# Edge counts from two short one-hots, and GpSimd's gather loop unrolled over fixed index columns

## The diff under test

Two parts. The count of a tile is taken from an outer product: a source number is split into its low seven bits and the block above them, and the block is joined with the place in the destination window to one number (0 to 639, or none if the edge lies outside the window). The one-hot of the low bits (128 columns) is multiplied with the one-hot of the joined number (640 columns), and the total still comes from the block of ones. Both one-hots and the split tables lie in the array of the old source one-hot. And GpSimd's loop over the 9 rounds is written out, so that every gather takes its index column from the resident array at a fixed place; the copies, their semaphore and the branch on the last round go.

```diff
+        src_low, src_pair = (half_parts[:, i * SRC:(i + 1) * SRC].bitcast(f32) for i in range(2))
+        low_hot = half_parts[:, 2 * SRC:2 * SRC + 2 * LOW].rearrange("p (a n) -> p a n", a=2)
+        pair_hot = half_parts[:, 2 * SRC + 2 * LOW:2 * (SRC + LOW + NB * WIN)].rearrange("p (a n) -> p a n", a=2)
...
-        idx = sb("idx", [P, Q, S * TPG], i32)
...
-                    with pool.Fori(0, NIT) as it:
-                        n = pool.snap(layer * (K * NIT) + k * NIT + it)
-                        uses = Uses(pool, n)
+                    for it in range(NIT):
+                        uses = Uses(pool, layer * (K * NIT) + k * NIT + it)
                         for u in range(U):
+                            g = it * U + u
                             uses.wait(msg_done, u - S)
-                            if u % S == 0:
-                                pool.tensor_copy(idx[:, u // S, :], src_all[:, bass.ds(it * (U * TPG) + u * TPG, S * TPG)]
-                                                 ).then_inc(idx_set, 1)
-                                pool.wait_ge(idx_set, n * Q + (u // S + 1))
                             pool.sem_inc(gate, 1)
-                            def gather_tiles(tiles):
-                                for t in tiles:
-                                    pool.indirect_dma_start(
-                                        out=rows[:, u % S, t * F:(t + 1) * F], out_offset=None, in_=table_d[half][:, :],
-                                        in_offset=bass.IndirectOffsetOnAxis(ap=idx[:, u // S, u % S * TPG + t:u % S * TPG + t + 1], axis=0),
-                                    ).then_inc(rows_in[u % S], 16)
...
+                            for t in range(TPG if g < NG - 1 else LAST_TILES):
+                                pool.indirect_dma_start(
+                                    out=rows[:, u % S, t * F:(t + 1) * F], out_offset=None, in_=table_d[half][:, :],
+                                    in_offset=bass.IndirectOffsetOnAxis(ap=src_all[:, g * TPG + t:g * TPG + t + 1], axis=0),
+                                ).then_inc(rows_in[u % S], 16)
...
-                for b in range(NB + 1):
-                    src_side = src_hot[:, q % 2, b * P:(b + 1) * P] if b < NB else ones_mat[:, :]
-                    mm = pe.matmul(ps_c[:, b * WIN:(b + 1) * WIN], src_side, dst_hot[:, j % 2, t, :],
-                                   start=(t == 0 and b % (512 // WIN) == 0), stop=(t == TPG - 1),
-                                   skip_group_check=True)
-                mm.then_inc(tile_counted[t], 1)
+                for first in range(0, NB * WIN, 512):
+                    end = min(first + 512, NB * WIN)
+                    pe.matmul(ps_c[:, first:end], low_hot[:, q % 2, :], pair_hot[:, q % 2, first:end],
+                              start=(t == 0), stop=(t == TPG - 1), skip_group_check=True)
+                pe.matmul(ps_c[:, NB * WIN:(NB + 1) * WIN], ones_mat[:, :], dst_hot[:, j % 2, t, :],
+                          start=False, stop=(t == TPG - 1), skip_group_check=True).then_inc(tile_counted[t], 1)
...
+            dve.tensor_scalar(src_part, src_all[:, :], LOW - 1, None, ALU.bitwise_and).then_inc(src_split, 1)
...
+            dve.tensor_scalar(src_pair, src_part, float(WIN), 1.0, ALU.mult, ALU.add).then_inc(src_split, 1)
+            dve.wait_ge(src_split, 4)
...
-                dve.tensor_copy(src_count[:, :], src_all[:, bass.ds(b * BT, BT)]).then_inc(count_slices, 1)
-                dve.wait_ge(count_slices, n * 2 + 2)
+                dve.tensor_copy(low_count[:, :], src_low[:, bass.ds(b * BT, BT)]).then_inc(count_slices, 1)
+                dve.tensor_copy(pair_count[:, :], src_pair[:, bass.ds(b * BT, BT)]).then_inc(count_slices, 1)
...
+                dve.tensor_scalar(rel_in, rel_count[:, :], win_now[:, 0:1], None, ALU.subtract).then_inc(count_slices, 1)
...
+                dve.tensor_tensor(pair_count[:, :], pair_count[:, :], inside, ALU.mult).then_inc(count_slices, 1)
+                dve.wait_ge(count_slices, n * 8 + 8)
...
-                dve.tensor_scalar(src_hot[:, q % 2, :], iota[:, :], src_count[:, q:q + 1], None, ALU.is_equal
-                                  ).then_inc(tile_hot[q % TPG], 1)
+                dve.tensor_scalar(low_hot[:, q % 2, :], iota[:, 0:LOW], low_count[:, q:q + 1], None, ALU.is_equal)
+                dve.tensor_scalar(pair_hot[:, q % 2, :], iota[:, 1:NB * WIN + 1], pair_count[:, q:q + 1], None,
+                                  ALU.is_equal).then_inc(tile_hot[q % TPG], 1)
```

More of the change, by code:

```diff
@@ L58 @@
 COUNT_MAX = 255
+LOW = P
 CUTOFF = 10.0
@@ L134, in gnn_program @@
         scratch = counts[:, :, :].rearrange("p b n -> p (b n)").bitcast(f32)
-        dst_i, _, len_raw, len_mask = (scratch[:, i * NG * TPG:(i + 1) * NG * TPG] for i in range(4))
-        dst_i = dst_i.bitcast(i32)
+        dst_i, src_part, len_raw, len_mask = (scratch[:, i * NG * TPG:(i + 1) * NG * TPG] for i in range(4))
+        dst_i, src_part = dst_i.bitcast(i32), src_part.bitcast(i32)
         ends, ends_all, span = (scratch[:, (4 * TPG + 2 * i) * NG:(4 * TPG + min(2 * i + 2, 5)) * NG] for i in range(3))
@@ L145, in gnn_program @@
         ends, ends_all = (t.rearrange("p (a g) -> p a g", a=2) for t in (ends, ends_all))
-        src_hot = sb("src_hot", [P, 2, NP], bf16)
+        hi_mid = sb("hi_mid", [P, 2, NP], bf16)
+        half_parts = hi_mid[:, :, :].rearrange("p a n -> p (a n)")
+        SRC = 2 * NG * TPG
+        src_low, src_pair = (half_parts[:, i * SRC:(i + 1) * SRC].bitcast(f32) for i in range(2))
+        low_hot = half_parts[:, 2 * SRC:2 * SRC + 2 * LOW].rearrange("p (a n) -> p a n", a=2)
+        pair_hot = half_parts[:, 2 * SRC + 2 * LOW:2 * (SRC + LOW + NB * WIN)].rearrange("p (a n) -> p a n", a=2)
         dst_hot = sb("dst_hot", [P, 2, TPG, WIN], bf16)
@@ L149, in gnn_program @@
         rel_count = sb("rel_count", [P, BT])
-        src_count = sb("src_count", [P, BT])
+        low_count = sb("low_count", [P, BT])
+        pair_count = sb("pair_count", [P, BT])
+        in_window = sb("in_window", [P, 3, BT])
         most_edges = sb("most_edges", [P, 1])
@@ L173, in gnn_program @@
         msg_flat = msg[:, :, :].rearrange("p b n -> p (b n)").bitcast(bf16)
-        hi, mid, lo = parts = [src_hot[:, 0, :], src_hot[:, 1, :], msg_flat[:, 0:NP]]
+        hi, mid, lo = parts = [hi_mid[:, 0, :], hi_mid[:, 1, :], msg_flat[:, 0:NP]]
         ps_h, ps_w, ps_a = (psum(name, 2) for name in ("ps_h", "ps_w", "ps_a"))
@@ L192, in gnn_program @@
         attr_in, rows_in = slot_sems("attr_in"), slot_sems("rows_in")
-        src_in, idx_set = sem("src_in"), sem("idx_set")
+        src_in, src_split = sem("src_in"), sem("src_split")
         mm1_done, log_done, ssp_done = (slot_sems(s) for s in ("mm1_", "log_", "ssp_"))
@@ L921, in _ @@
             dve.wait_ge(src_in, 16)
+            dve.tensor_scalar(src_part, src_all[:, :], LOW - 1, None, ALU.bitwise_and).then_inc(src_split, 1)
+            dve.wait_ge(src_split, 1)
+            dve.tensor_copy(src_low, src_part).then_inc(src_split, 1)
+            dve.wait_ge(src_split, 2)
+            dve.tensor_scalar(src_part, src_all[:, :], LOW.bit_length() - 1, None, ALU.arith_shift_right
+                              ).then_inc(src_split, 1)
+            dve.wait_ge(src_split, 3)
+            dve.tensor_scalar(src_pair, src_part, float(WIN), 1.0, ALU.mult, ALU.add).then_inc(src_split, 1)
+            dve.wait_ge(src_split, 4)
             dve.wait_ge(plan_in, 16)
@@ L994, in count_slices_now @@
             def count_slices_now(b, n):
+                rel_in, below, inside = (in_window[:, j, :] for j in range(3))
                 dve.tensor_copy(rel_count[:, :], rel[:, bass.ds(b * BT, BT)]).then_inc(count_slices, 1)
-                dve.tensor_copy(src_count[:, :], src_all[:, bass.ds(b * BT, BT)]).then_inc(count_slices, 1)
-                dve.wait_ge(count_slices, n * 2 + 2)
+                dve.tensor_copy(low_count[:, :], src_low[:, bass.ds(b * BT, BT)]).then_inc(count_slices, 1)
+                dve.tensor_copy(pair_count[:, :], src_pair[:, bass.ds(b * BT, BT)]).then_inc(count_slices, 1)
+                dve.wait_ge(count_slices, n * 8 + 3)
+                dve.tensor_scalar(rel_in, rel_count[:, :], win_now[:, 0:1], None, ALU.subtract).then_inc(count_slices, 1)
+                dve.wait_ge(count_slices, n * 8 + 4)
+                dve.tensor_scalar(below, rel_in, float(WIN), None, ALU.is_lt).then_inc(count_slices, 1)
+                dve.tensor_tensor(pair_count[:, :], pair_count[:, :], rel_in, ALU.add).then_inc(count_slices, 1)
+                dve.wait_ge(count_slices, n * 8 + 6)
+                dve.scalar_tensor_tensor(out=inside, in0=rel_in, scalar=0.0, in1=below, op0=ALU.is_ge, op1=ALU.mult
+                                         ).then_inc(count_slices, 1)
+                dve.wait_ge(count_slices, n * 8 + 7)
+                dve.tensor_tensor(pair_count[:, :], pair_count[:, :], inside, ALU.mult).then_inc(count_slices, 1)
```

(1 more changed line is left out.)

## The computation

```python
edge_index = jnp.stack([src, dst])
# first network, six layers
C = 0.5 * (jnp.cos(edge_length * PI / CUTOFF) + 1.0)
C = C * (edge_length <= CUTOFF) * (edge_length >= 0.0)
for l in range(L):                       # L = 6
    W = ssp(edge_attr @ mlp_w1[l] + mlp_b1[l]) @ mlp_w2[l] + mlp_b2[l]
    W = W * C[:, None]
    xf = h @ conv_w1[l]
    msg = xf[src] * W
    agg = jax.ops.segment_sum(msg, dst, num_segments=N)
    x2 = agg @ conv_w2[l] + conv_b2[l]
    h = h + (ssp(x2) @ lin_w[l] + lin_b[l])
x = _layernorm(x + h)
# second network, three layers
for l in range(3):
    agg = jax.ops.segment_sum(h[src], dst, num_segments=n)
    z = (1.0 + eps[l]) * h + agg
    hid = jnp.maximum(z @ W1[l] + b1[l], 0.0)
    h = hid @ W2[l] + b2[l]
x = _layernorm(x + h)
```

## Baseline

| What | Value |
|---|---|
| median of three runs | 5601.67 us (5593.53 to 5605.16) |
| profiled execution | 5594.33 us, span 5592.5 us |
| mean granted TensorE clock | 0.753 of full speed |
| busy: TensorE, VectorE, ScalarE, GpSimd | 83%, 49%, 35%, 70% |
| the chain that ended last | GpSimd 65%, issue 27%, TensorE 5% |
| gathers (L369) | 3870, 3869.8 us, mean 1000 ns |
| source one-hot (L1006, VectorE) | 648, 565.7 us, mean 887 ns |
| count products (L447, TensorE) | 12960 and 648, 427.6 and 117.8 us |

### Its profile

The page is one execution under the profiler, slowest core; times in us unless marked ns, Lnnn a source line. Parts: engine busy times, 40 slices in busy tenths (PEclk is TensorE's granted clock), DMA queues, the critical chain, the costliest instruction groups (busy, mean ns, idle before and its releaser), DMA issues.

```text
span 5592.5 us, 99987 instructions
## 1 busy us (share of the span) xinstructions
PE 4617.2 (83%) x32816; PEld 3460.7 (62%) x32817; DVE 2747.9 (49%) x5400; ACT 1959.5 (35%) x3161; POOL 3915.4 (70%) x4045
## 2 busy tenths in 40 slices
PE   7887888888888888888888888788888788888798
PEld 5666666666666666666666666666666666666544
DVE  5545454454555445454444555445554545454512
ACT  4333333333333333333333333333333333333312
POOL 7777776777776777776777777677777677777500
PEclk8778777777777777777777777777777777776799
DMA  4333333333333333333333333333333333333200
GB/s 128 92 94 93 93 94 86 93 93 94 94 91 90 90 94 93 95 95 83 96 92 96 93 96 87 94 92 94 94 94 95 88 92 93 92 96 92 70 2 10
DMA packets 272982, 494.92 MB, mean 88 GB/s; under 512 B 78522, under 2 KB 101380, under 8 KB 272676
## 3 DMA queue, kind: packets, MB, share of 16 engines
q0 software_dynamic: 123840, 253.87, 17.5%
q1 hardware_dynamic: 127164, 228.89, 13.6%
q10 hardware_dynamic: 21928, 11.64, 0.7%
HBM read 483.64 MB, written 10.46 MB: 88 GB/s over the span
## 4 chain that ended last, share of the span: by engine, by line
POOL 65%; issue 27%; PE 5%; DVE 1%; DMA 1%; POOLq 1%; ACT 0%; ACTq 0%; SPq 0%; DVEq 0%
POOL rows L369 64%; PE ps_pair L607 3%; POOL idx L362 1%; PE ps_a L435 0%; PE ps_a L595 0%; DMA node_table<-ex 0%; DMA rows<-node_table,idx 0%; PE ps_w L587 0%; DVE xc L1167 0%; PE ps_h L580 0%; PE ps_w L529 0%; PE ps_pair L535 0%; PE ps_h L565 0%; POOLq L365 0%; POOLq L362 0%
## 5 line engine op out<-in xcount | busy, mean ns | idle before, releaser
L369 POOL DMA_INDIRECT rows<-node_table,idx x3870 | 3869.8, 1000 | 1261.4 <-issue 1130.0
L425 PEld LDWEIGHTS ps_w<-edge_w,hid 128*128 128x128 f32 x7776 | 1375.4, 261 | 1832.3 <-issue 1827.2
L425 PE MATMUL ps_w<-edge_w,hid 128*128 128x128 f32 x7776 | 1498.4, 355 | 888.9 <-ACT ps_w L727 887.0
L727 ACT COPY ps_w<-seed_rows 128x512 f32<-128x512 f32 x972 | 572.8, 589 | 2810.1 <-DVE msg L982 2810.1
L490 PE MATMUL ps_h<-attr_buf,edge_w 112*128 112x512 f32 x1944 | 1479.9, 854 | 13.5 <-DVE hid L1069 13.5
L1069 DVE SCALAR_TENSOR_TENSOR hid<-xc,ps_h 128x512 f32<-128x512 f32 x972 | 668.1, 687 | 1352.7 <-ACT xc L750 1344.2
L435 PEld LDWEIGHTS ps_a<-onehot,msg 128*128 128x128 f32 x7776 | 1279.4, 249 | 9.1 <-DVE msg L982 7.7
L435 PE MATMUL ps_a<-onehot,msg 128*128 128x32 f32 x7776 | 1253.2, 314 | 7.4 <-DVE msg L982 7.1
L982 DVE TENSOR_TENSOR msg<-ps_w,rows 128x512 f32<-128x512 f32 x972 | 671.2, 690 | 877.2 <-DMA rows<-node_table,idx 875.1
L750 ACT ACTIVATE xc<-xc,half_col 128x512 f32<-128x512 f32 x972 | 701.5, 722 | 31.5
L748 ACT ACTIVATE xc<-ps_h 128x512 f32<-128x512 f32 x972 | 576.2, 593 | 312.1 <-PE ps_h L490 285.2
(11 more groups left out here) (129 smaller groups left out, 1073.6 us busy)
## 6 DMA issues: line engine op xcount, KB each, us to landing
attr_buf<-in_attr SPq DMA_DIRECT2D x972, 224.0 KB
rows<-node_table,idx POOLq DMA_INDIRECT x3870
node_table<-ex ACTq DMA_DIRECT2D x30, 256.0 KB, 2.4
hT<-in_xT SPq DMA_DIRECT2D x1, 1280.0 KB, 7.1
node_table<-rows ACTq DMA_DIRECT2D x5, 256.0 KB, 2.2
attr_buf<-in_xT SPq DMA_DIRECT2D x1, 1280.0 KB, 5.3
node_w<-in_node_w ACTq DMA_DIRECT2D x6, 193.0 KB, 3.2
out<-rows ACTq DMA_DIRECT2D x4, 256.0 KB
```

What stands on the lines that cost most here:

```text
L369: pool.indirect_dma_start(out=rows[:, u % S, t * F:(t + 1) * F], out_offset=None, in_=table_d[half][:, :], in_offset=bass.IndirectOffsetOn ...
L425: mm = pe.matmul(ps_w[u % 2][:, t * F:(t + 1) * F], hid[:, u % 3, t * P:(t + 1) * P], edge_w[:, EW_W2:EW_W2 + F], start=False, stop=(t == ...
L727: act.copy(ps_w[v % 2][:, :], seed_rows[:, :]).then_inc(seeded[v % S], 1)
```

## Measured

Run time went down by 5.4%.

The changed kernel took 5291.4 us (median of four runs, 5290.39 to 5295.35) beside 5597.6 us for the kernel before: a ratio of 0.9455, 95% interval 0.9438 to 0.9472. The profiled execution's span is 5293.5 us, 299 us less than before.

The account below looks back on a forecast made before the run. The prediction took GpSimd's gathers to bound the six edge layers. From 5602 us it took 116 us for index copies and 120 us for shorter gathers, giving about 5365 us, range 5285 to 5445 us.

Parts of the forecast that it names:

- What bounds the kernel, put down to GpSimd's gathers: Six edge layers: GpSimd's gathers follow at a fixed beat; VectorE's message product waits about 0.87 us per 512 edges for rows.
- The index copies, put at 116 us: GpSimd's path: 162 copies of 0.21 us and 131.4 us of gaps go, ordinary gaps stay: 34 + 131 - 49 = 116 us.
- the gap of 0.305 us between gathers stays: Between GpSimd's gathers: the 0.305 us gap stays, since index columns were already at fixed places inside a round.
- some 5.0 us a group: Six edge layers: the pace per group of 512 edges, stated beside the forecast time of about 5365 us.
- lengthened gathers come from the long comparison: Gathers lengthen while VectorE builds the long source one-hot: 1.47 us instead of 0.94 in one overlap; all lengthening 217 us.
- What shorter comparisons give back, put at 120 us: Gathers beside VectorE's source one-hot: comparison falls from 2560 columns to 640 and 128, taking back some 120 of 217 us.
- the estimate of 0.37 us: VectorE's source one-hot: estimated comparison time after the change, about 0.37 us instead of 0.88.
- TensorE's saving, counted as nothing: TensorE's count products: 21 small products of a tile become 3, but TensorE waits for rows through VectorE; counted as nothing.
- The way to the other side, a stall because the written-out program has to be fetched: GpSimd's unrolled program: fetching loses 0.3 us a group, 290 us over 972 groups, about 5655 us; chance of slower 0.05.

## Afterwards

### Why the prediction was right, and where its sum was short

**The main cause.** GpSimd's gathers set the end, before and after, and the change shortened their beat in two places: about 182 us because VectorE no longer runs comparisons of 2560 columns, 0.89 us each, that hold gathers up, and about 115 us because the copies of index columns went. With the new counts alone the kernel took 5420.81 us (ratio 0.9662) and the mean gather fell from 1000 to 954 ns; with GpSimd's loop written out alone it took 5482.19 us (0.9775) and the mean stayed at 999 ns.

**What bounds the kernel, put down to GpSimd's gathers: right.** VectorE's message product waited for rows in both profiles (877 us before, 591 us after), and the last gather came 297 us earlier in a span that fell by 299 us.

**The index copies, put at 116 us: right.** Each of the 162 copies cost 0.21 us and a gap of 0.81 us where an ordinary gap is 0.305 us. The written-out loop alone gained 117 to 136 us by its interval, and 117 us between the profiled spans (5592.5 and 5475.5 us). The copies lay on the chain, and the gathers and ordinary gaps stayed as they were, so count times cost gave the gain.

**That the gap of 0.305 us between gathers stays: right.** After the change 1272.1 us are idle before 3869 gathers, 0.329 us each with six gaps at layer boundaries in it; the median gap is 0.305 us in both traces. Only the "some 5.0 us a group" of 512 edges beside the sum doesn't fit it: that is four undisturbed beats of 1.249 us, while 5365 us stands for about 5.16 us, and after the change a group took 5.10 us ((4974.7 - 23.4) / 971).

**That lengthened gathers come from the long comparison: right.** Of the 217 us by which gathers of before exceeded 944 ns, 196 us lie in gathers that overlapped one of those comparisons in time (summed over the trace); gathers that met none exceeded it by 7 ns on average.

**What shorter comparisons give back, put at 120 us: too small, and the step that failed.** The prediction scaled the lengthening with VectorE's comparison time, from 0.88 us to an estimated 0.37 us a tile, a figure for which it gave no row. Both halves were off. The two short comparisons last 0.265 and 0.398 us and overlap, so that together they hold VectorE for 0.55 us a tile (356 us / 648) where the long one held it for 0.87 (566 us / 648). By that rule only some 80 us would have come back (217 x 0.32 / 0.87), and some 55 us if their durations are added up; yet 182 us did. That the forecast came as near as it did was in part luck: the estimate of 0.37 us, too low, made up for part of what the rule missed. What counts is how long a single comparison goes on without a break. With the loop written out, the old counts and the old products, one comparison of 2560 columns lengthened the gathers by 214 us in all, two of 1280 by 87 us and four of 640 by 48 us, while VectorE's time for them rose from 567 to 682 and 861 us. Cutting it in four brought the kernel with the written-out loop from 5482.19 to 5310.03 us.

The trace of before shows a shape that fits. A comparison that began 0.1 to 0.2 us into a gather lengthened it by 194 ns on average, at 0.2 to 0.3 us by 312 ns, at 0.4 to 0.5 us by 441 ns; one that began at 0.5 us or later mostly left it alone (152 of 252 such gathers were less than 30 ns longer) and lengthened the next, by 269 ns on average. The ends are sharper. Of the 624 gathers that were lengthened by more than 100 ns, 168 ended 0.11 to 0.13 us after the end of a comparison (0.119 at the median) and 388 others 0.79 to 0.84 us after one (0.816). So a gather seems to need something that the comparison holds at two places of its course, about 0.13 us after its start and 0.12 us before its end (0.944 - 0.816 and 0.944 - 0.119), and to wait there until the comparison ends. A comparison of 0.88 us, set against a beat of 1.25 us, nearly always covers such a place; one of 0.4 us often falls between. Why a comparison that begins after 0.5 us mostly passes the second place without effect stays open. The largest lengthening before, 1706 - 944 = 762 ns, stays below the comparison's 887 ns. That it is these places and no others was read from the trace and not tried by itself.

The Trainium skill, page SBUF — State Buffer, section "Who interferes with whom", says that VectorE and GpSimd share a pair of SBUF ports as an exclusive lock, which an instruction of VectorE in a 2-port mode keeps for its whole length. The trace agrees: 556 of the 624 lengthened gathers end at one of two nearly fixed distances behind a comparison, and no lengthening exceeds one. A gather that had begun up to 0.5 us before the comparison was held too, by 108 to 441 ns on average, so what it takes first, if anything, does not cover it from its start. The trace shows neither the port nor the mode that the comparison ran in.

**TensorE's saving, counted as nothing: right.** TensorE's busy time fell by 349 us (4617.2 to 4268.4 us). Yet a kernel with the loop written out that kept all 21 products of a tile and cut the comparison in four reached a ratio of 0.9464 (0.9447 to 0.9481), and the whole change 0.9455 (0.9438 to 0.9472): the intervals overlap, so no gain from fewer products can be measured. The 10 us between the two profiled spans (5303.5 and 5293.5 us) are no more than the 13 us by which the gathers differ (3701.1 and 3687.9 us). Nor is the fall of the busy time mostly a matter of fewer products: with all of them kept it fell to 4344.6 us, at a mean granted clock of 0.802 instead of 0.753.

**The way to the other side, a stall because the written-out program has to be fetched: did not come.** With the loop written out, alone or with the new counts, the gathers' idle time is 1272 us, within a microsecond in both, and the median gap stays at 0.305 us; a stall of 0.3 us a group would have added 290 us. The instruction queue with most packets moved 0.66 MB in place of 0.31, so more of the program was moved, and no gap before the gathers shows it.

### What to carry to other kernels

Where GpSimd issues indirect gathers on the path that sets the end, look at the gathers' mean beside their median, and at what VectorE does during the long ones: it may be better to give VectorE more instructions and more busy time, each of them short, than one long one. Here four pieces of the same comparison, a change of a few lines, gave within the intervals what the new counting scheme gave. Judge such a loss by the length of one instruction against the gather's beat and not by the sum of the instructions' times. And a copy between gathers that the next gather has to wait for costs its own time and that wait: here 0.21 us and a gap of 0.81 us in place of 0.305.

### What was not expected of the hardware

The lengthening falls faster than the length of a piece. With one comparison of 0.89 us cut into two of 0.57 us, 41% of it was left (87 of 214 us), and with four of 0.40 us 22% (48 us), over the same columns and with the pieces back to back. Eight pieces in 2.59 us overlapped three gathers that took 0.95 us each, so a gather gets in between two of them.

VectorE's other long instructions differ. The clamp that reads a product from TensorE's output memory, PSUM (it writes hid, 687 ns), overlapped 1174 gathers after the change, which were 0 ns longer on average. The instructions with two operands in SBUF that build the edges' destination one-hots (a comparison of 422 ns and a product of 415 ns) seem to act at the first of the two places alone. Take the gathers after the change that met none of the source comparisons. The 220 at whose start one of these instructions was running were 93 ns longer on average, 253 at most; 577 that met one only later were 9 ns longer at most. These 220 make up 20 of the 35 us that are left of the lengthening.
